# Zero rows at the region ends of a sorted mixture-of-experts stage: half of them moved to earlier blocks of the SyncE queue, their addresses read eight at a time

## The chip, the cores and the metric

One core of a Trainium2 chip runs the whole program. The time is device microseconds (us) of one execution, the median of the runs of one kernel. TensorE is PE, VectorE DVE, ScalarE ACT, GpSimd POOL, SyncE SP; "SPq" and "ACTq" are the instruction queues of SP and ACT as far as they issue transfers or read registers.

## What is computed

`x` is 64 graphs of 128 nodes with 128 features. A three-layer graph network is added to it, then a mixture of eight experts, of which every node takes its best two:

```python
x = x + gnn(layernorm(x), adj * adj, W1, W2, W3)         # relu between the layers
tokens = x.reshape(8192, 128)
t = layernorm(tokens)
probs = softmax(t @ router_w.T);  rw, re = top_k(probs, 2);  rw = rw / rw.sum(-1)
out = t
for e in range(8):
    out = out + combine[:, e] * (gelu(t @ w1[e] + b1[e]) @ w2[e] + b2[e])
return x + out
```

`combine` is a node's weight for expert `e`, zero for the six that it does not take.

## The kernel before

The program has two parts that overlap a little. For some 270 us it works through 16 groups of 512 nodes (tokens): graph network, second norm, router. The last group is later done "densely", all eight experts on all of its tokens. For the other 15 groups each token's row (normalised values, residual, two weights, its number: 260 floats, 1040 bytes) is written by POOL into a buffer in DRAM, `sorted_rows`, which has one region for each of the 28 possible pairs of experts. A region is a whole number of blocks of 128 rows, so the last block of a region is only partly filled. What follows a region's last token must hold the mark "no token", and so 128 rows of `empty_rows` are written behind each region's last row: 28 **fills** of 130 KB, whose row numbers are in `ends_int`, made by DVE (L747) after the 15th group and announced by the semaphore `ends_known`.

The second part runs 87 blocks (0 to 86) of 128 sorted rows. Two lists say where they lie: the first has blocks 0 to 24, full blocks that are known after 13 groups, the second has blocks 25 to 86. Only from block 33 (`SURE`) on can a block be a partly filled one.

The work of block j:

- SP reads the block's slot from the list into a register (L348, eight slots at a time), issues the load of its rows into `block_rows` (L385, 130 KB, 24 buffers) and the load of the pair's first weights into `block_up` (L390, 129 KB, 8 buffers). The second of these waits until ACT has done block j-8 (`block_hid_ready`). All of this is one instruction stream, in order. At block 33 it waits for all 28 fills (`ends_filled`).
- PE turns the rows (L1102, "the turn" of block j, two blocks ahead), multiplies by `block_up` (L1111, one block ahead), adds a bias (L1120) and multiplies by the second weights (L1124).
- ACT copies the turned rows out of PSUM (L950, "the turn-out", for block j+1) and then does the two Gelus of block j (L958, "the Gelu" below is the first of the pair).
- DVE weighs and adds (L821, L826), and POOL stores the 128 output rows, 64 KB, by an indirect transfer (L545).

At blocks 9, 18, 27 and so on PE and ACT also do one expert of the dense group (L1135, L1151, L969).

The fills are split. The first 14 are issued by ACT, two after the Gelus of each of blocks 12 to 18 (L1008). The other 14 are issued by SP, two behind the loads of each of blocks 25 to 31 (L397), just behind the first blocks of the second list. Each pair of fills is preceded by an instruction that reads two row numbers out of `ends_int` into registers (L355). The two queues know nothing of each other. The order on each engine is the order in which the code is written:

```python
if 0 <= j - EARLY < (FILLS[1][1] - FILLS[1][0]) // FILLS_AT_ONCE:     # SP; EARLY is 25
    sp.wait_ge(ends_known, 1)
    fill_ends(FILLS[1][0] + (j - EARLY) * FILLS_AT_ONCE)
```

Of the kernel before, what the change touches and what calls it, by code (L numbers as in the profile page):

```python
# [6 lines left out]
def gnn_moe_kernel(  # L7
# [34 lines left out]
    GROUPS, P, GF = x.shape  # L42
# [19 lines left out]
    EARLY = EARLY_GROUPS * T // P - (PAIRS - 1)  # L62
# [3 lines left out]
    AT_ONCE = 8  # L66
# [9 lines left out]
    DONE = 16  # L76
# [9 lines left out]
    DENSE_DOWN = 2  # L86
    FILLS = ((0, PAIRS // 2), (PAIRS // 2, PAIRS))
    FILLS_AT_ONCE = 2
    FILL_BEHIND = 12
    FAR = 2.0 * NOWHERE * P  # L90

    ctx = ExitStack()
    with ctx:
# [259 lines left out]
        def load_ends(engine, low, high):  # L353
# [3 lines left out]
                skip_runtime_bounds_check_because="a region's first row and at most TOKENS behind it")  # L357
            return values

        def dense_at(j, behind):  # L360

            e, off = divmod(j - behind - DENSE_FROM, DENSE_EVERY)
            return e if 0 <= e < E and off == 0 else None
# [10 lines left out]
        def _(sp):  # L374
# [16 lines left out]
                             pair_up[bass.ds(pair_of(slot), 1)].rearrange("o p h -> (o p) h")  # L391
                             ).then_inc(block_up_loaded[u], DONE)

            def fill_ends(low):

                for end in load_ends(mybir.EngineType.SP, low, low + FILLS_AT_ONCE):
                    sp.dma_start(sorted_rows[bass.ds(end, P), :], empty_rows[:]).then_inc(ends_filled, DONE)  # L397

            load_x(0)
            sp.dma_start(adj_sb[:], adj_t).then_inc(graph_loaded, DONE)  # L400
            sp.dma_start(w1_raw[:], gnn_w1).then_inc(w1_loaded, DONE)
# [19 lines left out]
                load_x(group)  # L421

            slots_at = ()
            for j in range(BLOCKS):
                if j == 0:
                    sp.wait_ge(nowhere_filled, DONE)
                    for group in range(EARLY_GROUPS - ROW_BUFS, EARLY_GROUPS):
                        sp.wait_ge(rows_placed[group % ROW_BUFS], rows_landed(group))
                    sp.wait_ge(list_ready, 1)
                if j == EARLY:  # L430
                    for group in range(SORTED - ROW_BUFS, SORTED):
                        sp.wait_ge(rows_placed[group % ROW_BUFS], rows_landed(group))
                    sp.wait_ge(list_ready, 2)
                if j == SURE:
                    sp.wait_ge(ends_filled, PAIRS * DONE)
                if chunk_of(j) is not None:
                    slots_at, chunk_at = load_slots(mybir.EngineType.SP, j), j
                load_block(j, slots_at[j - chunk_at])
                if j == BLOCKS - 2:
                    sp.wait_ge(dense_added, E)  # L440
                    sp.dma_start(out[(GROUPS - 1) * T:GROUPS * T].rearrange("(p b) f -> p b f", b=B),
                                 dense_sum[:]).then_inc(dense_stored, DONE)
                if 0 <= j - EARLY < (FILLS[1][1] - FILLS[1][0]) // FILLS_AT_ONCE:
                    sp.wait_ge(ends_known, 1)
                    fill_ends(FILLS[1][0] + (j - EARLY) * FILLS_AT_ONCE)
            sp.wait_ge(dense_stored, DONE)
            for r in range(BLOCK_BUFS):
                last = max(j for j in range(BLOCKS) if j % BLOCK_BUFS == r)
# [458 lines left out]
        def _(act):  # L907
# [86 lines left out]
            block_turn_out(0)  # L994
            block_turn_out(1)
            block_hidden(0)
            for j in range(1, BLOCKS):
                block_turn_out(j + 1) if j + 1 < BLOCKS else None
                block_hidden(j)
                if j == 5:  # L1000
                    turned(GROUPS - 1)
                if dense_at(j, 0) is not None:
                    dense_hidden(dense_at(j, 0))
                if 0 <= j - FILL_BEHIND < (FILLS[0][1] - FILLS[0][0]) // FILLS_AT_ONCE:
                    act.wait_ge(ends_known, 1)
                    low = FILLS[0][0] + (j - FILL_BEHIND) * FILLS_AT_ONCE
                    for end in load_ends(mybir.EngineType.Activation, low, low + FILLS_AT_ONCE):
                        act.dma_start(sorted_rows[bass.ds(end, P), :], empty_rows[:]).then_inc(ends_filled, DONE)  # L1008

        @block.tensor  # L1010
        def _(pe):
# [267 lines left out]
```

## Time and profile before

| | us |
|---|---|
| median of 3 runs | 414.29 |
| lowest, highest | 413.03, 414.93 |
| the profiled execution | 415.99 |
| its span, first to last instruction | 414.3 |

In the profiled execution PE is busy for 383.1 us (92% of the span), POOL for 236.3, DVE for 243.9 and ACT for 213.7; the granted clock is 0.982 on average. The chain of work that ended last gives 81% of the span to PE, 5% to DVE and 5% to SP's queue. All times below are us from the start of the span.

### The profile page before, as it was taken

The page shows a single profiled execution, that of the slowest core. Times are in us where ns is not written, and L with a number is a line of the kernel's source. Part 1 is how long each engine was busy: PE and PEld are TensorE (multiplying, and loading weights), DVE is VectorE, ACT ScalarE, POOL GpSimd, SP SyncE. Part 2 cuts the span into 40 slices and gives each one's busy share as a digit, 9 for nine tenths or more (in the row PEclk, how much of TensorE's full clock was granted, in tenths as well). Part 3 has the DMA queues.
Part 4 walks back from the last instruction along what each step waited for, and adds up shares of the span by engine and source line. Part 5 has one row for each costly group of instructions (what it writes and reads, how often), then busy time and mean ns, then how long its engine had stood idle before and what let it go on. Part 6 is the DMA issues. An engine that isn't in the chain of part 4 may idle for free.

```text
span 414.3 us, 9343 instructions
## 1 busy us (share of the span) xinstructions
PE 383.1 (92%) x2771; PEld 349.3 (84%) x2771; DVE 243.9 (59%) x1114; ACT 213.7 (52%) x511; POOL 236.3 (57%) x332
## 2 busy tenths in 40 slices
PE   5598999999999999999999999989779599999993
PEld 5487989989989989989989988867768599999892
DVE  1614367577577576576586566789535346656562
ACT  2244544544644644644644545365347366766671
POOL 5181245475575574474564563475776356766775
PEclk9989999999999999999999999999899989999997
DMA  6019212022022022022021011586798778888850
GB/s 207 6 56 318 69 25 79 13 66 78 14 65 77 6 74 68 11 78 63 17 78 53 0 54 39 161 260 193 214 300 228 202 223 265 243 241 228 235 145 0
DMA packets 42799, 49.24 MB, mean 119 GB/s; under 512 B 6865, under 2 KB 37266, under 8 KB 42747
## 3 DMA queue, kind: packets, MB, share of 16 engines
q1 hardware_dynamic: 35070, 34.84, 30.8%
q0 software_dynamic: 5664, 11.94, 8.0%
q10 hardware_dynamic: 2016, 1.86, 1.3%
q8 instruction: 23, 0.38, 0.4%
q14 instruction: 26, 0.21, 0.2%
HBM read 32.53 MB, written 17.85 MB: 122 GB/s over the span
## 4 chain that ended last, share of the span: by engine, by line
PE 81%; DVE 5%; SPq 5%; issue 3%; ACTq 1%; POOL 1%; ACT 1%; DMA 1%; POOLq 0%; DVEq 0%
PE chain_ps L1061 13%; PE pair_ps L1013 8%; PE pair_ps L1015 7%; PE pair_ps L1014 7%; PE pair_ps L1041 7%; PE pair_ps L1124 7%; PE h_ps L1111 7%; PE ax_ps L1022 3%; PE route_ps L1082 3%; PE h_ps L1031 3%; PE ax_ps L1102 2%; PE h_ps L1033 2%; PE h_ps L1032 2%; PE pair_ps L1120 2%; PE turn_ps L1074 1%
## 5 line engine op out<-in xcount | busy, mean ns | idle before, releaser
L545 POOL DMA_INDIRECT out_dram<-block_out,block_rows x87 | 85.4, 981 | 40.8 <-issue 21.5
L536 POOL DMA_INDIRECT sorted_rows<-rows,dest x60 | 58.8, 981 | 68.4 <-DVE dest L739 44.8
L934 ACT ACTIVATE h_t<-pair_ps 128x512 f32<-128x512 f32 x64 | 38.3, 598 | 86.9 <-PE pair_ps L1015 84.9
L1061 PE MATMUL chain_ps<-w_sb,h_t 128*128 128x128 f32 x512 | 67.5, 275 | 0.0
L1061 PEld LDWEIGHTS chain_ps<-w_sb,h_t 128*128 128x128 f32 x512 | 64.8, 191 | 2.8
L958 ACT ACTIVATE block_hid<-h_ps,block_up 128x128 f32<-128x128 f32 x174 | 54.3, 365 | 13.9 <-PE h_ps L1111 12.8
L821 DVE SCALAR_TENSOR_TENSOR block_sum<-pair_ps,block_rows 128x128 f32<-128x128 f32 x87 | 30.4, 350 | 48.6 <-PE pair_ps L1124 47.8
L1013 PE MATMUL pair_ps<-ah_hi,w_hi 128*128 128x512 f32 x128 | 55.3, 432 | 4.0 <-DVE a_lo L594 3.3
L1124 PE MATMUL pair_ps<-down_sb,block_hid 128*128 x348 | 55.4, 283 | 0.2 <-ACT block_hid L958 0.2
L1111 PE MATMUL h_ps<-block_xt,block_up 128*128 128x128 f32 x348 | 55.4, 283 | 0.0
L1015 PE MATMUL pair_ps<-ah_hi,w_lo 128*128 128x512 f32 x128 | 51.0, 398 | 0.0
L1014 PE MATMUL pair_ps<-ah_lo,w_hi 128*128 128x512 f32 x128 | 51.0, 398 | 0.0
L1111 PEld LDWEIGHTS h_ps<-block_xt,block_up 128*128 128x128 f32 x348 | 47.2, 197 | 2.2 <-issue 2.0
L1124 PEld LDWEIGHTS pair_ps<-down_sb,block_hid 128*128 128x128 f32 x348 | 46.8, 195 | 2.1 <-issue 0.6
L594 DVE TENSOR_TENSOR ax_lo<-ax_ps,ax_hi 128x512 fp32r<-128x512 f32 x16 | 11.1, 692 | 53.0 <-ACT ax_hi L919 53.0
L950 ACT ACTIVATE block_xt<-ax_ps 128x128 f32<-128x128 f32 x87 | 24.1, 276 | 34.5 <-PE ax_ps L1102 23.2
L500 POOL TENSOR_TENSOR rstd<-var,neg_half 128x4 f32<-128x4 f32 x32 | 33.1, 1033 | 2.5
L1102 PE MATMUL ax_ps<-ident,block_rows 128*128 128x128 f32 x87 | 25.0, 287 | 9.3 <-DMA block_rows<-sorted_rows 4.8
L826 DVE SCALAR_TENSOR_TENSOR block_out<-pair_ps,block_rows,block_sum 128x128 f32<-128x128 f32 x87 | 30.5, 351 | 3.1
L1013 PEld LDWEIGHTS pair_ps<-ah_hi,w_hi 128*128 128x128 f32 x128 | 24.6, 192 | 8.3 <-issue 3.4
L1041 PE MATMUL pair_ps<-a_t,h 128*128 128x128 f32 x256 | 31.6, 276 | 0.0
L498 POOL TENSOR_TENSOR var<-moments,eps 128x4 f32<-128x4 f32 x32 | 6.6, 208 | 43.0 <-DVE moments L583 42.8
(161 smaller groups left out, 737.4 us busy)
## 6 DMA issues: line engine op xcount, KB each, us to landing
block_rows<-sorted_rows SPq DMA_DIRECT2D x87, 130.0 KB, 2.9
block_up<-in_pair_up SPq DMA_DIRECT2D x87, 129.0 KB
x_sb<-in_x SPq DMA_DIRECT2D x16, 256.0 KB, 3.0
down_sb<-in_pair_down SPq DMA_DIRECT2D x1, 3584.0 KB, 15.5
sorted_rows<-empty_rows SPq DMA_DIRECT2D x15, 130.0 KB, 5.5
sorted_rows<-empty_rows ACTq DMA_DIRECT2D x14, 130.0 KB
out_dram<-block_out,block_rows POOLq DMA_INDIRECT x87, 3.2
sorted_rows<-rows,dest POOLq DMA_INDIRECT x60, 2.7
```

Of the source, the lines that this page charges most:

```text
L536: nc.gpsimd.indirect_dma_start(out=sorted_rows, out_offset=bass.IndirectOffsetOnAxis(ap=dest[group % 2][:, b:b + 1], axis=0), in_=rows[r][ ...
L545: nc.gpsimd.indirect_dma_start(out=out, out_offset=bass.IndirectOffsetOnAxis(ap=block_rows[r][:, ID_AT:ID_AT + 1].bitcast(u32), axis=0), i ...
L934: nc.scalar.activation(h2_t[:, j, :], pair_ps[j % 2][:], ACT.Relu).then_inc(h2_ready, 1)
L958: last = nc.scalar.activation(block_hid[j % 2][:, t * P:(t + 1) * P], block_hid_ps[j % 2][:, t * P:(t + 1) * P], ACT.Gelu, bias=block_up[u ...
L1013: nc.tensor.matmul(dst, w_hi, v_hi, start=start, stop=False)
L1014: nc.tensor.matmul(dst, w_hi, v_lo, start=False, stop=False)
L1015: return nc.tensor.matmul(dst, w_lo, v_hi, start=False, stop=stop)
L1041: last = nc.tensor.matmul(pair_ps[k][:, b * P:(b + 1) * P], h1[:, b, k * P:(k + 1) * P], a_t[:], start=True, stop=True)
L1061: last = nc.tensor.matmul(chain_ps[:, b * F:(b + 1) * F], h2_t[:, j, b * P:(b + 1) * P], w3_sb[:, j, :], start=(j == 0 and b == 0), stop=( ...
L1102: nc.tensor.transpose(block_xt_ps[:, 0:P], block_rows[r][:, 0:F], ident[:]).then_inc(block_turned, 1)
L1111: last = nc.tensor.matmul(block_hid_ps[j % 2][:, t * P:(t + 1) * P], block_up[u][:, t * P:(t + 1) * P], block_xt[j % 2][:], start=True, st ...
L1124: last = nc.tensor.matmul(y[:, t * F:(t + 1) * F], block_hid[j % 2][:, t * P:(t + 1) * P], down_sb[:, bass.ds(pair, 1), t * F:(t + 1) * F] ...
```

## The change

`FILL_BEHIND` becomes a pair: ACT's fills still start at block 12, and SP's start at block 17 where they stood behind block 25. A helper `fills_at` gives the regions of a block and, where a multiple of `AT_ONCE` (8) regions has been reached, the regions whose row numbers are to be read. So each queue reads twice: eight numbers, four blocks later the other six. The numbers wait in registers (`ends_at`) until their fill is issued. Which regions are filled by which queue, two at a block, and what a fill writes do not change.

```diff
-    FILL_BEHIND = 12
+    FILL_BEHIND = (12, 17)
...
+        def fills_at(which, j):
+            low, high = FILLS[which]
+            at = low + (j - FILL_BEHIND[which]) * FILLS_AT_ONCE
+            if not low <= at < high:
+                return (), None
+            read = (at, min(at + AT_ONCE, high)) if (at - low) % AT_ONCE == 0 else None
+            return range(at, min(at + FILLS_AT_ONCE, high)), read
...  SP, behind the loads of block j
-                if 0 <= j - EARLY < (FILLS[1][1] - FILLS[1][0]) // FILLS_AT_ONCE:
+                regions, read = fills_at(1, j)
+                if read is not None:
                     sp.wait_ge(ends_known, 1)
-                    fill_ends(FILLS[1][0] + (j - EARLY) * FILLS_AT_ONCE)
+                    ends_at.update(zip(range(*read), load_ends(mybir.EngineType.SP, *read)))
+                for q in regions:
+                    sp.dma_start(sorted_rows[bass.ds(ends_at.pop(q), P), :], empty_rows[:]).then_inc(ends_filled, DONE)
...  ACT, behind the Gelus of block j
-                if 0 <= j - FILL_BEHIND < (FILLS[0][1] - FILLS[0][0]) // FILLS_AT_ONCE:
+                regions, read = fills_at(0, j)
+                if read is not None:
                     act.wait_ge(ends_known, 1)
-                    low = FILLS[0][0] + (j - FILL_BEHIND) * FILLS_AT_ONCE
-                    for end in load_ends(mybir.EngineType.Activation, low, low + FILLS_AT_ONCE):
-                        act.dma_start(sorted_rows[bass.ds(end, P), :], empty_rows[:]).then_inc(ends_filled, DONE)
+                    ends_at.update(zip(range(*read), load_ends(mybir.EngineType.Activation, *read)))
+                for q in regions:
+                    act.dma_start(sorted_rows[bass.ds(ends_at.pop(q), P), :], empty_rows[:]).then_inc(ends_filled, DONE)
```

Below, "ISA" stands for the register arithmetic ahead of a transfer, and a changed line number is all that separates many rows.

SP before, from the loads of block 25: a read and two fills stand between the loads of every two blocks.

```order
L348 TENSOR_LOAD listed [waits rows_placed2,list_ready,rows_placed1,rows_placed0]
L385 ISA [waits block_stored1]
L385 DMA block_rows<-sorted_rows 128x260
L390 ISA [waits block_hid_ready]
L390 DMA block_up<-in_pair_up 128x258
L355 TENSOR_LOAD ends_int [waits ends_known]
L397 ISA
L397 DMA sorted_rows<-empty_rows 128x260
L397 ISA
L397 DMA sorted_rows<-empty_rows 128x260
L385 ISA [waits block_stored2]
L385 DMA block_rows<-sorted_rows 128x260
```

SP now, from the loads of block 17:

```order
L394 DMA block_rows<-sorted_rows 128x260
L399 ISA [waits block_hid_ready]
L399 DMA block_up<-in_pair_up 128x258
L355 TENSOR_LOAD ends_int [waits ends_known]
L453 ISA
L453 DMA sorted_rows<-empty_rows 128x260
L453 ISA
L453 DMA sorted_rows<-empty_rows 128x260
L394 ISA
L394 DMA block_rows<-sorted_rows 128x260
L399 ISA [waits block_hid_ready]
L399 DMA block_up<-in_pair_up 128x258
```

The fills moved eight blocks up, ahead of the loads of blocks 18 to 24, and behind block 25 none is left.

ACT before, from the first fills (behind block 12) on:

```order
L355 TENSOR_LOAD ends_int [waits ends_known]
L1008 ISA
L1008 DMA sorted_rows<-empty_rows 128x260
L1008 ISA
L1008 DMA sorted_rows<-empty_rows 128x260
L950 ACTIVATE block_xt<-ax_ps 128x128 [waits block_hid_product,block_turned]
L958 ACTIVATE block_hid<-h_ps,block_up 128x128 [waits block_y_product,block_hid_product]
L958 ACTIVATE block_hid<-h_ps,block_up 128x128
L355 TENSOR_LOAD ends_int [waits ends_known]
L1008 ISA
L1008 DMA sorted_rows<-empty_rows 128x260
```

ACT now, from the same place:

```order
L355 TENSOR_LOAD ends_int [waits ends_known]
L1018 ISA
L1018 DMA sorted_rows<-empty_rows 128x260
L1018 ISA
L1018 DMA sorted_rows<-empty_rows 128x260
L958 ACTIVATE block_xt<-ax_ps 128x128 [waits block_hid_product,block_turned]
L966 ACTIVATE block_hid<-h_ps,block_up 128x128 [waits block_y_product,block_hid_product]
L966 ACTIVATE block_hid<-h_ps,block_up 128x128
L1018 ISA
L1018 DMA sorted_rows<-empty_rows 128x260
L1018 ISA
```

The read stands ahead of the fills of block 12 and of block 16 alone; behind blocks 13, 14, 15, 17 and 18 it is gone.

## Rows read from the trace of the kernel before

**Rows 1.** Waits in 284 to 415, PE's (us in total, times, longest).

```profile
PE ax_ps L1102 <- DMA block_rows<-sorted_rows: 4.8, 5, 1.7
```

**Rows 2.** Waits in 264 to 415, SP's queue.

```profile
SPq L390 <- ACT block_hid L958: 12.2, 10, 2.2
SPq L348 <- DMA sorted_rows<-empty_rows: 1.2, 1, 1.2
```

**Rows 3.** Chain that ended last, 290 to 339 (start us, us, what).

```profile
299.31 0.39 ACTq L355
...
300.45 0.04 ACTq L1008
...
301.51 0.04 ACT block_xt L950
...
328.77 2.03 DMA block_rows<-sorted_rows
...
338.47 0.86 PE turn_ps L1135 x2
```

**Rows 4.** Timeline of ACT: start us, us, engine, line, work, count, idle before.

```profile
291.92 0.62 ACT L958 ACTIVATE block_hid<-h_ps,block_up 128x128 f32<-128x128 f32 x2 [0.17 <-PE h_ps L1111]
...
294.75 1.83 ACTq L1008 DMA_DIRECT2D sorted_rows<-empty_rows  x2
...
299.17 0.28 ACT L950 ACTIVATE block_xt<-ax_ps 128x128 f32<-128x128 f32 x1 [1.69 <-PE h_ps L1111]
...
308.08 0.62 ACT L958 ACTIVATE block_hid<-h_ps,block_up 128x128 f32<-128x128 f32 x2
...
337.95 0.63 ACT L958 ACTIVATE block_hid<-h_ps,block_up 128x128 f32<-128x128 f32 x2 [0.17 <-PE h_ps L1111]
...
340.11 0.63 ACT L958 ACTIVATE block_hid<-h_ps,block_up 128x128 f32<-128x128 f32 x2
...
362.71 0.62 ACT L958 ACTIVATE block_hid<-h_ps,block_up 128x128 f32<-128x128 f32 x2 [0.17 <-PE h_ps L1111]
```

**Rows 5.** Line L355 (ns min/median/max, first and last start).

```profile
L355 ACTq TENSOR_LOAD <-ends_int x7: 500/680/1249, 291.9 to 306.2; - x7
L355 SPq TENSOR_LOAD <-ends_int x7: 479/618/810, 304.9 to 324.1; - x7
```

**Rows 6.** Timeline of SP's queue: loads of blocks 17, 18, 26, 33 and 34.

```profile
286.18 0.33 SPq L390 DMA_DIRECT2D block_up<-in_pair_up  x1
...
289.43 0.33 SPq L390 DMA_DIRECT2D block_up<-in_pair_up  x1
...
307.35 0.35 SPq L385 DMA_DIRECT2D block_rows<-sorted_rows  x1
...
328.77 0.33 SPq L385 DMA_DIRECT2D block_rows<-sorted_rows  x1
...
329.85 0.33 SPq L385 DMA_DIRECT2D block_rows<-sorted_rows  x1
```

**Rows 7.** Stretches: us, engines busy, granted clock, DMA share, GB/s.

```profile
286.00:304.00 18.00, 14.08 (x94) 12.12 (x93) 10.18 (x47) 7.05 (x25) 12.66 (x13) 0.91 0.80 237
304.00:312.00 8.00, 6.92 (x56) 6.14 (x55) 3.96 (x13) 4.08 (x14) 5.63 (x6) 1.00 1.02 294
```

**Rows 8.** Timeline of PE: turns of blocks 33 and 34; PE alone in one stretch.

```profile
330.84 0.39 PE L1102 MATMUL ax_ps<-ident,block_rows 128*128 128x128 f32 x1 [0.69 <-DMA block_rows<-sorted_rows]
...
332.97 0.42 PE L1102 MATMUL ax_ps<-ident,block_rows 128*128 128x128 f32 x1
...
332.00:333.00 1.00, 1.00 (x7) 0.50 0.77 228
```

**Rows 9.** Timeline of DVE: the row numbers of the region ends.

```profile
281.25 0.16 DVE L747 CAST ends_int<-ends 1x28 uint32<-1x28 f32 x1
```

**Rows 10.** Timeline of POOL: stores of blocks 4 and 86.

```profile
291.19 0.98 POOL L545 DMA_INDIRECT out_dram<-block_out,block_rows  x1 [0.30 <-issue]
...
410.87 0.98 POOL L545 DMA_INDIRECT out_dram<-block_out,block_rows  x1 [0.30 <-issue]
```

More of the change, by code:

```diff
@@ L392, in load_block @@
                              ).then_inc(block_up_loaded[u], DONE)
-            def fill_ends(low):
-                for end in load_ends(mybir.EngineType.SP, low, low + FILLS_AT_ONCE):
-                    sp.dma_start(sorted_rows[bass.ds(end, P), :], empty_rows[:]).then_inc(ends_filled, DONE)
             load_x(0)
@@ L423, in _ @@
             slots_at = ()
+            ends_at = {}
             for j in range(BLOCKS):
@@ L996, in _ @@
             block_hidden(0)
+            ends_at = {}
             for j in range(1, BLOCKS):
```

## The prediction

> **What bounds the kernel now.** The shares of the whole span say PE, but the change touches 46 us of it, and there I read the waits, then the chain, then the queues. PE waits 4.8 us directly for rows of blocks [rows 1], which is only the visible part: the chain of waits runs through ACT's queue around 300 and through SP's from 302 to 329, and comes back to PE with the rows of block 33 [rows 3]. The pace is best read from the Gelus. Block 12 has its first at 291.92, block 19 at 308.08, block 36 at 337.95 [rows 4]. So blocks 12 to 18, behind which ACT issues its fills, take 16.16 us, or 2.31 each, and the 17 blocks from 19 to 36 take 29.87. Where nothing is filled, from block 37 (340.11) to block 54 (362.71), the same number of blocks with the same share of dense work takes 22.60 us, or 1.33 each [rows 4]. Hence two stages: **stage 1** (Gelu 12 to Gelu 19) is set by ACT's instruction stream, **stage 2** (Gelu 19 to Gelu 36) by SP's. Before stage 1 and behind stage 2 PE is the bound.
>
> Why ACT sets stage 1: from one turn-out to the next it takes 299.17 to 301.51, 2.34 us. The read of two row numbers begins 0.14 into that; the first instruction of the two fills follows at 300.45, and the next turn-out 1.06 later [rows 3, 4]. Why SP sets stage 2: from the rows of block 26 (307.35) to those of block 33 (328.77) it needs 21.42 us for seven blocks, 3.06 each, where two loads without a fill take 1.08 (328.77 to 329.85) [rows 6]. Its lead of eight blocks is used up by block 29, and PE then lives from one load to the next. At block 33 SP also waits 1.2 us for the last fills [rows 2].
>
> **Part 1: reads taken off ACT.** Seven reads become two. A read is not the execution time of ACT's arithmetic but a stop of its queue: 0.50 to 1.25 us, median 0.68 [rows 5]. The read at 299.31 begins while the turn-out of 299.17 (0.28 us) still runs and the Gelus are yet to come: the queue runs ahead of the arithmetic [rows 3, 4]. Without it I take 0.14 + 1.06 + 0.05 for the dispatch of the Gelus = 1.25 us for a block with fills, the value nearest to the row at 300.45; the other bound is that the fills would wait for the end of the Gelus (0.62), 0.17 + 0.62 + 1.06 = 1.85. Seven blocks are then four plain ones at 1.25 (5.0), block 18 with the dense expert at 1.25 + 0.9 (PE's product for it is 0.86 [rows 3]) = 2.15, and two with a read at 1.25 + 0.68 = 1.93 each (3.86; a read of eight numbers is one instruction too, I price it as one of two and allow up to 1.25). One pair of fills took 1.83 instead of about 0.88 [rows 4]; I keep this stall of 0.95, as I see no reason in the change for it to go. Sum 11.96. PE's clock stood at its half level for about 3.2 us of this stretch (a mean of 0.91 over 18 us [rows 7]); with a block at 2.13 us on that level (330.84 to 332.97 [rows 8]) against ACT's 1.25, a repeat would cost 1.3. I add 0.5. Stage 1: **12.5 us, a gain of 3.7**; bounds 11.0 (no stall, no low level) and 16.
>
> **Part 2: SP's fills gone from stage 2.** Seven reads and 14 fills leave the loads of blocks 25 to 31. SP then has 1.08 us of instructions for a block against 1.33 of PE's pace, and the wait of 1.2 at block 33 goes, the last fill being some ten blocks old. What is late next is PE itself: 22.60.
>
> **Part 3: where they now stand.** SP's queue behind block 17: the semaphore it waits for is ready at 281.4 [rows 9], the load of block 17 is issued at 286.18 [rows 6], so no wait. Queued behind each pair of fills are the loads of the next block. Fourteen fills cost 14 x 0.54 = 7.6 us of issue (1.08 for two, as for two loads [rows 6]) and two reads 1.3. SP stood idle for 12.2 us in all between 264 and 415 for the Gelus of eight blocks before, 2.2 of them at block 18 [rows 2, 6], most of them in just this place. By its instructions alone SP gets from 286.18 to the rows of block 25 in 8 x 1.08 + 7.6 + 1.3 + 0.8 for the list = 18.3, at 304.5. PE wants the turn of block 25 about 6 us behind Gelu 19 (five blocks at 1.33, less the half block by which a turn leads), and Gelu 19 is now at 291.92 + 12.5 = 304.4: at 310.4. In time by instructions.
>
> **The DMA engines** are the tighter cover. In 304 to 312, when both queues fill, their share is 1.02 at 294 GB/s [rows 7]. I take that as full. From 286.2 until the rows of block 25 must have come: eight blocks of loads (8 x 259 KB), 28 fills (3640 KB), some 15 stores (960 KB, one each 1.28 us [rows 10]), together 6672 KB or 6.83 MB. At 294 GB/s this is 23.2 us: ready at 309.4 plus up to a microsecond to arrive, for 310.4. Blocks 25 and on need 323 KB each, 1.12 us at that rate, against 1.33. So it just holds, with waits where it comes unevenly; I take **0.9 us**, bounds 0 and, at the 237 GB/s that 286 to 304 averaged [rows 7], 28.8 us or 315, thus 4.6. The Trainium skill ("DMA: Bandwidth & Descriptors", section "Issuing engines are not separate DMA queues") speaks against the change here: transfers started by different engines run on the same 16 DMA engines, so that starting them from two at once saves only issue time. The share of 1.02 bears it out. The same page ("Specifications") puts the limit of HBM for a core at about 358 GB/s; by that the 6.83 MB would take 19.1 us and the 0.9 would fall away.
>
> Stage 2: 22.60 + 0.9 = **23.5 us, a gain of 6.4**.
>
> **The sum.** 3.7 + 6.4 = 10.1; nothing behind Gelu 36 (337.95) changes, PE is back to back there. There is a floor: POOL's stores follow each other at best every 0.98 + 0.30 = 1.28 us; from block 4 at 291.19, 82 more put the last at 396.2, and with the 3.4 us from it to the end of the span (410.87 to 414.3) at 399.6 [rows 10]. POOL was behind in stage 1 and caught up thanks to the stalls; 14.7 is the most that can be gained. The span becomes 414.3 - 10.1 = 404.2. The profiled execution's span is the median of the runs within 0.01 (414.29), so I forecast a median of **404.2**.
>
> **Rivals.**
> *Full DMA engines.* The fills of SP and ACT fall together, and SP's loads queue behind its own fills. For it: the share of 1.02, and the rule above. Against it: the 1.2 us of slack just computed, and DMA time that is free before 292. Price: 4.6 in place of 0.9 in stage 2, at worst 407.9; with a repeated low level, 408.7.
> *The fills of ACT wait for its Gelus.* 1.85 in place of 1.25 for five blocks, 3.0 more in stage 1, but then the DMA engines have more time and the 0.9 goes: 404.2 + 3.0 - 0.9 = 406.3. Against it: nothing in the queue orders a transfer behind them.
> *Everything is hidden.* No stall, no low level, no DMA wait: stage 1 in 11.0, stage 2 in 22.6, or 401.8; the floor is 399.6.
> *Slower than before.* The fills ahead of blocks 18 to 24 starve PE early, PE's idle time drops its clock to the half level, and at that level a block takes 2.13 instead of 1.33 us [rows 8]. This eats the gain of 10.1 from 13 blocks at the half level on, that is some 27 us of it; the trace shows about 3 us of it at a time. With 16 blocks, 416.6.
> *The move doesn't take effect.* If SP stood at block 17 until the row numbers came, its fills would be where they were. They come 5 us ahead.
>
> **Chances.** The forecast (402.5 to 406) 0.55; full DMA engines 0.17; ACT's wait 0.06; everything hidden 0.16; slower 0.03; little or no change, 0.03. The range, 400.8 to 408.8, takes in the first four but for their edges. 0.5% (2 us) is about what a measurement of this kernel can tell from no change: faster by more 0.95, within 0.02, slower 0.03.
>
> **What would show it.** Part 1: turn-outs of ACT 1.2 to 1.3 us apart behind blocks 13 to 15, Gelu 19 near 304.4. Parts 2 and 3: rows of block 25 issued near 304.5 and of block 33 near 314, no wait for fills at block 33, PE's waits for rows under 1 us, Gelu 36 near 328. DMA: share near 1.0 from 292 to 309, and rows that take over 3 us to come. Wrong would be: Gelu 19 at 307 or later (part 1), or PE waiting for rows of blocks 22 to 26 by more than 2 us (part 3).

## Result and profile after the change

| | before | changed |
|---|---|---|
| median, us | 414.29 (413.03 to 415.35, 5 runs) | 410.13 (409.11 to 410.71, 5 runs) |
| profiled execution, us | 415.99 | 410.71 |
| its span, us | 414.3 | 409.0 |

The ratio is 0.9905, with a 95% interval of 0.9877 to 0.9934: faster by about 4 us, where 10.1 were forecast and 404.2 was expected. The sign was right, the size was not, and 410.13 lies above the range of 400.8 to 408.8.

Both stages moved in the forecast direction. The timeline of ACT in the changed kernel has the first Gelus of blocks 12, 13, 19 and 36 (the Gelus are now L966, the fills L1018), the rows that answer to [rows 4]:

```profile
291.76 0.62 ACT L966 ACTIVATE block_hid<-h_ps,block_up 128x128 f32<-128x128 f32 x2 [0.17 <-PE h_ps L1121]
...
293.93 0.36 ACT L966 ACTIVATE block_hid<-h_ps,block_up 128x128 f32<-128x128 f32 x1
294.01 0.34 ACTq L1018 DMA_DIRECT2D sorted_rows<-empty_rows  x1
294.18 0.37 ACT L966 ACTIVATE block_hid<-h_ps,block_up 128x128 f32<-128x128 f32 x1
...
295.57 0.65 ACTq L1018 DMA_DIRECT2D sorted_rows<-empty_rows  x1
...
296.37 1.24 ACTq L1018 DMA_DIRECT2D sorted_rows<-empty_rows  x1
297.72 0.28 ACT L958 ACTIVATE block_xt<-ax_ps 128x128 f32<-128x128 f32 x1 [1.61 <-issue]
...
298.99 0.28 ACT L958 ACTIVATE block_xt<-ax_ps 128x128 f32<-128x128 f32 x1 [0.48 <-PE h_ps L1121]
...
306.47 0.62 ACT L966 ACTIVATE block_hid<-h_ps,block_up 128x128 f32<-128x128 f32 x2
...
333.08 0.62 ACT L966 ACTIVATE block_hid<-h_ps,block_up 128x128 f32<-128x128 f32 x2 [0.17 <-PE h_ps L1121]
```

Stage 1 took 14.71 us (306.47 - 291.76) in place of 16.16, stage 2 26.61 in place of 29.87. The forecast had 12.5 and 23.5. The fill at 294.01 is issued between the two Gelus of its block, so fills do not wait for the Gelus, and from the turn-out at 297.72 to the next at 298.99 a block with two fills took 1.27 us, against the forecast 1.25. But the issues at 295.57 and 296.37 took 0.65 and 1.24 us where 0.34 is normal.

The timeline of SP's queue, with the loads of block 17 (the second one), 18, 22, 25 and 33 and some fills (L453), answers to [rows 6]:

```profile
286.74 0.33 SPq L399 DMA_DIRECT2D block_up<-in_pair_up  x1
289.09 0.90 SPq L453 DMA_DIRECT2D sorted_rows<-empty_rows  x2
290.17 0.35 SPq L394 DMA_DIRECT2D block_rows<-sorted_rows  x1
...
295.53 0.75 SPq L399 DMA_DIRECT2D block_up<-in_pair_up  x1
296.46 1.69 SPq L453 DMA_DIRECT2D sorted_rows<-empty_rows  x2
...
303.34 0.36 SPq L394 DMA_DIRECT2D block_rows<-sorted_rows  x1
...
311.24 0.33 SPq L394 DMA_DIRECT2D block_rows<-sorted_rows  x1
...
320.92 0.33 SPq L394 DMA_DIRECT2D block_rows<-sorted_rows  x1
```

The rows of block 33 are issued at 320.92 in place of 328.77, and behind block 25 SP needs 1.08 us for a block where it does not wait for a Gelu, as forecast. But block 25 is reached at 311.24, where the forecast had 304.5. The chain of waits tells why. At 286 it is in SP's queue, and it does not leave it until the issue of the rows of block 24; then it waits for them to land. Its pieces of over 0.7 us from there on, and the first of PE behind them, are:

```profile
287.13 1.80 SPq L355
...
295.53 0.75 SPq L399
...
296.46 1.15 SPq L453
...
298.90 0.87 SPq L399
...
299.82 1.92 SPq L355
...
303.94 0.75 SPq L399
...
305.41 0.76 SPq L453
...
308.40 0.73 SPq L348
...
309.30 4.35 DMA block_rows<-sorted_rows
...
314.11 0.87 PE h_ps L1121 x4
```

The two reads (L355) take 1.80 and 1.92 us where 0.65 was put down, issues take 0.75 to 1.15 in place of 0.35, and the chain has 4.35 us from the issue of the rows of block 24 to PE's use of them; [rows 3] had 2.03 for those of block 33. A per-line view of the two queues (ns min/median/max, first and last start) answers to [rows 5]:

```profile
L355 SPq TENSOR_LOAD <-ends_int x2: 1799/1860/1922, 287.1 to 299.8; - x2
L355 ACTq TENSOR_LOAD <-ends_int x2: 848/1339/1830, 291.8 to 299.1; - x2
```

By stretches (us, engines busy, clock, DMA share, GB/s, as in [rows 7]), the DMA engines are full from 292 to 312, and not full before that:

```profile
286.00:292.00 6.00, 5.58 (x41) 4.84 (x42) 5.39 (x32) 2.75 (x9) 3.66 (x4) 1.00 0.64 189
292.00:304.00 12.00, 8.80 (x65) 7.53 (x64) 5.45 (x18) 5.09 (x20) 8.99 (x10) 1.00 1.04 315
304.00:312.00 8.00, 5.57 (x41) 4.61 (x39) 3.81 (x12) 3.30 (x11) 5.68 (x6) 1.00 1.07 302
314.00:317.00 3.00, 3.00 (x16) 2.88 (x16) 1.05 (x3) 1.18 (x4) 0.98 (x1) 0.50 0.94 261
```

The last row is PE's clock at its half level behind the wait for the rows of block 23 (1.8 us, the only direct wait of PE for a load that is left, where [rows 1] had 4.8 in five). Those rows were issued at 306.35 and PE turned them at 312.27, so that landing took most of 5.9 us: SP's issue was late and the full DMA engines were slow, both at once.

How the loss divides between the stages is not the same in every execution. A second profile of the same changed kernel, taken with the later runs (below), has a span of 406.7 us. Its first Gelus of blocks 12, 19 and 36, and one stretch of it:

```profile
291.14 0.62 ACT L966 ACTIVATE block_hid<-h_ps,block_up 128x128 f32<-128x128 f32 x2 [0.17 <-PE h_ps L1121]
...
307.32 0.62 ACT L966 ACTIVATE block_hid<-h_ps,block_up 128x128 f32<-128x128 f32 x2
...
330.57 0.62 ACT L966 ACTIVATE block_hid<-h_ps,block_up 128x128 f32<-128x128 f32 x2 [0.17 <-PE h_ps L1121]
...
302.00:306.00 4.00, 3.90 (x14) 2.84 (x15) 1.06 (x4) 1.37 (x5) 3.09 (x4) 0.57 1.05 312
```

Here stage 1 took 16.18 us, as long as before, and stage 2 took 23.25, as forecast; the half level of PE's clock fell into stage 1. Both stages together took 41.3 us in the first profile and 39.4 in the second, where 46.0 were needed before and 36.0 were forecast. Common to both is SP's queue: the rows of block 25 are issued at 311.24 and at 309.64, behind a load of block 17 at 286.74 and at 285.74.

From block 36 on nothing changed: from its Gelu to the end of the span it is 76.3 us before and 75.9 now.

### The profile page after: what moved, and what is told of

Same layout as the page of the kernel before. It is cut to its first block, busy times and chain, and to the rows that moved or that the text cites. A ratio compares the mean times of both kernels' runs of the same rounds, so it can differ in the third digit from the quotient of the medians.

```text
span 409.0 us, 9333 instructions
## 1 busy us (share of the span) xinstructions
PE 381.1 (93%) x2771; PEld 348.3 (85%) x2771; DVE 243.9 (60%) x1114; ACT 213.6 (52%) x511; POOL 236.2 (58%) x332
## 4 chain that ended last, share of the span: by engine, by line
PE 84%; SPq 5%; DVE 4%; issue 2%; POOL 1%; DMA 1%; ACT 1%; POOLq 0%; DVEq 0%
PE chain_ps L1071 14%; PE pair_ps L1023 8%; PE pair_ps L1134 8%; PE h_ps L1121 8%; PE pair_ps L1024 7%; PE pair_ps L1025 7%; PE pair_ps L1051 7%; PE ax_ps L1032 3%; PE route_ps L1092 3%; PE h_ps L1041 3%; PE ax_ps L1112 2%; PE pair_ps L1130 2%; PE h_ps L1043 2%; PE h_ps L1042 2%; SPq L453 2%
## 5 line engine op out<-in xcount | busy, mean ns | idle before, releaser
L966 ACT ACTIVATE block_hid<-h_ps,block_up 128x128 f32<-128x128 f32 x174 | 54.4, 365 | 13.7 <-PE h_ps L1121 13.1
L1051 PEld LDWEIGHTS pair_ps<-a_t,h 128*128 128x128 f32 x256 | 29.9, 192 | 0.4 <-ACT h L932 0.4
```

Source lines behind the costliest of these rows:

```text
L966: last = nc.scalar.activation(block_hid[j % 2][:, t * P:(t + 1) * P], block_hid_ps[j % 2][:, t * P:(t + 1) * P], ACT.Gelu, bias=block_up[u ...
L1051: last = nc.tensor.matmul(pair_ps[k][:, b * P:(b + 1) * P], h1[:, b, k * P:(k + 1) * P], a_t[:], start=True, stop=True)
```

## The experiments

The forecast left two explanations for a small gain: the DMA engines are full (theory D), or the instruction queues of SP and ACT need longer than put down (theory Q), by the length of reads (R) or because two queues that issue at once hold each other up (C). Each run is timed against the kernel before on the same chip; ratios have their 95% interval. The profiles of single executions of one kernel differ by about 2 us (409.0 and 406.7 for the changed kernel), so verdicts rest on the ratios and the profiles serve for durations of one kind of instruction.

**The move alone.** Every pair of fills keeps its own read.

```diff
-            read = (at, min(at + AT_ONCE, high)) if (at - low) % AT_ONCE == 0 else None
+            read = (at, at + FILLS_AT_ONCE)
```

> The changed kernel with one part undone: SP's fills stand behind blocks 17 to 23, but every pair of fills has its own read of two row numbers, as in the kernel before (14 reads in place of 4). Theory Q (the instruction queues of ACT and SP are what the new stretch from Gelu 12 to Gelu 25 waits for; a read of six or eight numbers took 1.8 to 1.9 us on SP and 0.85 and 1.83 on ACT, one of two about 0.65): SP's reads cost 7 x 0.65 = 4.6 in place of 3.7, ACT's 4.6 in place of 2.7, so about as fast as the changed kernel or 1 to 2 us slower, 410 to 412 us. Theory D (the 16 DMA engines are full from 292 to 312, instructions don't matter): 410 us, the reads change nothing, share of the DMA engines still 1.0 from 292 to 312.

Measured: 409.43 us, ratio 0.9894 (0.9864 to 0.9924), as good as the whole change. Its seven reads on SP took 0.49 to 1.21 us each.

**The reads alone.**

```diff
-    FILL_BEHIND = (12, 17)
+    FILL_BEHIND = (12, 25)
```

> The other part alone: row numbers read eight and six at a time on both queues, SP's fills behind blocks 25 to 31 as before. Theory Q: ACT's stretch (Gelu 12 to Gelu 19) falls from 16.2 to about 13, SP's seven filled blocks need 2.16 us each and two reads of 1.9, 19 in place of 21.4; PE starves from block 28 on as before, and the total is 411 to 412 us. Theory D: the fills of ACT and SP still don't all fall together, the DMA engines stay below full except 304 to 310, and the gain is what the queues give, also 411 to 412; it tells the worth of the reads, and with the run of the move alone whether the two add up.

Measured: 413.13 us, ratio 0.9992 (0.9959 to 1.0025): nothing. Its profile shows the gain come and go. Gelu 19 stands at 305.60, 2.3 us earlier than before counted from Gelu 12, but Gelu 36 at 336.87, since the stretch from 19 to 36 is then 31.3 us: SP starves PE as before, and its two reads took

```profile
L355 SPq TENSOR_LOAD <-ends_int x2: 1287/1992/2697, 303.0 to 315.9; - x2
```

so 4.0 us in all, against 4.4 for the seven short ones of [rows 5]. With these two runs the change's gain is that of the move. "Eight at a time" bought nothing that could be measured.

**Twice the bytes.** Each fill writes 256 rows from a wider tile, with as many instructions and descriptors as before. SP's fills (ACT's are changed alike, and `empty_twice` is made like `empty_rows`):

```diff
-                    sp.dma_start(sorted_rows[bass.ds(ends_at.pop(q), P), :], empty_rows[:]).then_inc(ends_filled, DONE)
+                    sp.dma_start(sorted_rows[bass.ds(ends_at.pop(q), 2 * P), :].rearrange("(p k) w -> p (k w)", k=2), empty_twice[:]).then_inc(ends_filled, DONE)
```

> The changed kernel with each of the 28 fills writing 256 rows from a source with two rows to a partition: twice the bytes (260 KB each, 3.64 MB more in all), the same number of instructions and of descriptors. Theory D: 3.73 MB more at the 310 GB/s of the full stretch are 12 us more, nearly all of it in the path, 418 to 422 us. Theory Q: the issue of a transfer takes the queue the same time whatever it moves, so 410 to 412 us; if stalls of the issue (0.6 to 1.2 us in place of 0.35) come from full DMA engines they become more, and it is D.

Measured: 419.76 us, ratio 1.016 (1.0113 to 1.0207), 10 us above the changed kernel. Its stretches:

```profile
292.00:304.00 12.00, 8.00 (x52) 7.22 (x51) 5.11 (x17) 3.29 (x12) 8.95 (x11) 0.79 1.04 342
304.00:312.00 8.00, 6.67 (x26) 5.22 (x26) 1.93 (x6) 2.38 (x9) 3.81 (x4) 0.50 1.02 362
312.00:320.00 8.00, 6.65 (x50) 5.67 (x49) 3.39 (x11) 3.74 (x12) 2.92 (x3) 0.96 1.05 356
```

3.73 MB more at 350 GB/s are 10.7 us, about what was lost, and the engines stay full 8 us longer, to 320. So the added bytes are in the path. That they account for all 10 us is not shown: by the clock column PE stood at its half level for some 13.7 us of these stretches, against some 3.4 in the changed kernel. The issues grew longer too. One ACT issue after another, in its timeline:

```profile
298.69 1.10 ACTq L1023 DMA_DIRECT2D sorted_rows<-empty_twice  x1
...
299.95 2.10 ACTq L1023 DMA_DIRECT2D sorted_rows<-empty_twice  x1
```

Between 280 and 320 the two queues have 26 issues of over 0.4 us here, against 14 in the changed kernel, with the same instructions. So theory Q in its pure form, that an issue costs the queue the same whatever it moves, fell here. A single long issue proves little: the kernel before, with its bytes as they were and the DMA share at 0.77 in 312 to 316, has this one, with none of ACT's beside it:

```profile
314.18 1.63 SPq L390 DMA_DIRECT2D block_up<-in_pair_up  x1
```

**SP's fills from block 14.** `FILL_BEHIND = (12, 14)`.

> The changed kernel with SP's fills three blocks earlier, behind blocks 14 to 20 (row numbers are ready at 281.3, SP issues the loads of block 14 at 281 to 282). SP's fills then run ahead of ACT's for about three blocks, where the DMA share was 0.64 (286 to 292). Theory D: some 5 fills move from the full stretch to a free one, 5 x 0.42 = 2 us less, 408 us. Theory Q: SP's queue is ahead by the time it stood idle waiting for Gelus (up to 3 us at blocks 14 to 18), fewer pairs of issues collide with ACT's, 407 to 408 us. Both say faster; D wants the share at 1.0 for a shorter time, Q wants the issue stalls and the length of reads to fall. Slower than the changed kernel (over 411) would say that early fills delay the loads of blocks 15 to 20.

Measured: 409.15 us, ratio 0.990 (0.9871 to 0.993): the same as the changed kernel. Neither the gain of 2 us nor the loss appeared.

**One fill behind a block.**

```diff
-    FILLS_AT_ONCE = 2
+    FILLS_AT_ONCE = 1
-    FILL_BEHIND = (12, 17)
+    FILL_BEHIND = (9, 14)
```

> The changed kernel with one fill behind a block in place of two, on both queues: ACT behind blocks 9 to 22, SP behind blocks 14 to 27, numbers still read eight at a time. Same 28 fills, same bytes. Theory D (the DMA engines are full from 292 to 312; what the change gains is bounded by how early the 3.73 MB of fills start and by the share that stood free, 0.64 in 286 to 292): the fills start at 284, 7 us earlier on ACT, the free share is used, and ACT's cycle with one fill is 0.14 + 0.53 + 0.05, under PE's 1.11, so ACT no longer sets stage 1: Gelu 36 at 329 to 331 in place of 333.1, 406 to 408.5 us. Theory C (what costs is that both queues issue at once and stall each other): as many collisions, each costs less, 408 to 410 us.

Measured: 408.45 us, ratio 0.9881 (0.9837 to 0.9925). ACT no longer sets stage 1: it took 9.6 us in this profile. But stage 2 grew to 27.9, so most of what ACT gave was only moved to where the loads come late: 37.5 us for both stages, against 41.3 and 39.4 in the two profiles of the changed kernel. The interval overlaps that of the changed kernel.

**All fills on SP.**

```diff
-    FILLS = ((0, PAIRS // 2), (PAIRS // 2, PAIRS))
+    FILLS = ((0, 0), (0, PAIRS))
```

with SP's first fill behind block 14.

> All 28 fills on SP, two behind each of blocks 14 to 27, none on ACT. Theory C (both queues at once): no collisions are left, issues take 0.35 us, ACT runs at PE's pace; SP needs 2.16 us for each of 14 blocks and four reads, 37 us from 283, rows of block 28 issued at about 320, which PE wants at some 315: about 409 to 411 us. Theory D: from 283 to the rows of block 28 there are 14 x 259 KB, 3640 KB and 20 stores, 8.7 MB, 28 us at 310 GB/s, 311: the DMA engines are below full (share about 0.85) and SP's instructions are the bound, the same 409 to 411. Issue stalls over 0.4 us would tell: if they go, they came from two queues at once; if they stay, from full engines.

Measured: 413.72 us, ratio 0.9984 (0.996 to 1.0008): the gain is gone. PE's waits for loads are back:

```profile
PE ax_ps L1112 <- DMA block_rows<-sorted_rows: 6.9, 7, 1.7
```

This was 3 us worse than I expected. One queue did not issue 28 fills and the loads at PE's pace, even with nothing beside it, so the second queue is worth its collisions. PE's clock was at its half level for some 10 us in this profile, behind those waits, which is part of the loss. Issues over 0.4 us became few, 4 between 280 and 320, though the engines' share was also lower (0.87 to 0.90 in 292 to 312), so by itself it does not separate the two causes. Its four reads of row numbers, from places 0, 8, 16 and 24, were a surprise:

```profile
L355 SPq TENSOR_LOAD <-ends_int x4: 298/648/847, 282.6 to 315.6; - x4
```

**The halves swapped.** SP fills regions 0 to 13, ACT 14 to 27.

```diff
-    FILLS = ((0, PAIRS // 2), (PAIRS // 2, PAIRS))
+    FILLS = ((PAIRS // 2, PAIRS), (0, PAIRS // 2))
```

> The changed kernel with the two halves of the regions swapped: SP fills regions 0 to 13, ACT 14 to 27. Nothing else differs, so the time is that of the changed kernel, 409 to 411 us. It asks why the read of eight numbers took 1.80 us on SP (numbers 14 to 21) and 0.85 on ACT (0 to 7), and 1.83 to 1.92 of the last six on both, where the read of eight slots from another tile takes 0.54. If the place of the numbers does it, SP's first read falls to about 0.8 and ACT's first rises to 1.8; if the engine or the moment does it, SP's stays at 1.8 and ACT's at 0.85.

Measured: 408.72 us (two runs), ratio 0.9873 (0.9812 to 0.9934), not to be told from the changed kernel. The reads changed sides:

```profile
L355 SPq TENSOR_LOAD <-ends_int x2: 747/976/1206, 285.9 to 296.0; - x2
L355 ACTq TENSOR_LOAD <-ends_int x2: 2441/2478/2516, 291.1 to 299.8; - x2
```

Eight numbers from place 0 took 0.75 us on SP here and 0.85 on ACT in the changed kernel; eight from place 14 took 1.80 on SP there and 2.44 on ACT here. The place of the numbers decides here, and not the engine.

**Fewer weight bytes.** The loads of first weights of blocks 17 to 32 move 16 of 128 partitions.

```diff
-                sp.dma_start(block_up[u][:],
-                             pair_up[bass.ds(pair_of(slot), 1)].rearrange("o p h -> (o p) h")
+                some = 16 if 17 <= j < 33 else P
+                sp.dma_start(block_up[u][0:some, :],
+                             pair_up[bass.ds(pair_of(slot), 1), 0:some, :].rearrange("o p h -> (o p) h")
```

> The changed kernel, but the loads of the first weights of blocks 17 to 32 move 16 of the 128 partitions (the rest of the buffer keeps an older pair's weights, so those blocks are computed with other weights; the work of every engine is the same). 16 x 113 KB = 1.85 MB less in the same number of instructions. Theory D: 1.85 MB at 310 GB/s are 6 us of the full stretch; as ACT's own time for its fills becomes the bound before all of it is used, 3 to 5 us less, 405 to 407 us, with issue stalls shorter. Theory Q (instructions of the queues): no change, 409 to 411 us.

Measured: 408.86 us, ratio 0.9889 (0.9842 to 0.9935). The expected 3 to 5 us did not come, although the share fell:

```profile
304.00:312.00 8.00, 7.09 (x59) 6.50 (x59) 3.92 (x12) 4.76 (x16) 6.17 (x7) 1.00 0.85 247
312.00:320.00 8.00, 7.16 (x54) 6.04 (x54) 3.65 (x11) 4.98 (x17) 5.29 (x7) 1.00 0.65 169
```

So bytes alone are not the bound at their present number, while added bytes cost about their time. Theory D in its pure form fell too. Nor did the issues become shorter: 16 of over 0.4 us between 280 and 320, against 14 in the changed kernel.

**Aligned reads.** The second half of the numbers starts at place 16, and every read is one of eight from 0, 8, 16 or 24. So two things change at once: where the reads of the second half start, and that the two reads of six become reads of eight.

```diff
-        ends_int = sb("ends_int", [1, PAIRS], u32)
+        ends_int = sb("ends_int", [1, 4 * AT_ONCE], u32)
...
+            at = low if low < PAIRS // 2 else low + 2 * AT_ONCE - PAIRS // 2
...
-                ends_int[0:1, low:high], engines=[engine], min_val=0, max_val=(NOWHERE - 1) * P,
+                ends_int[0:1, at:at + AT_ONCE], engines=[engine], min_val=0, max_val=(NOWHERE - 1) * P,
...
-                    nc.vector.tensor_copy(ends_int[:], ends[0:1, :]).then_inc(ends_known, 1)
+                    nc.vector.tensor_copy(ends_int[0:1, 0:PAIRS // 2], ends[0:1, 0:PAIRS // 2])
+                    nc.vector.tensor_copy(ends_int[0:1, 2 * AT_ONCE:2 * AT_ONCE + PAIRS // 2],
+                                          ends[0:1, PAIRS // 2:]).then_inc(ends_known, 1)
```

> The changed kernel with the row numbers laid out so that every read of them is one of eight numbers from place 0, 8, 16 or 24 (the second half of the numbers starts at place 16, two places between are unused; DVE writes them in two pieces). Nothing else differs. Theory R (reads of eight from place 14 and reads of six are the slow ones, 1.2 to 2.5 us, those from 0, 8 and 16 take 0.53 to 0.85): SP's two reads fall from 3.7 to about 1.5 us and ACT's from 2.7 to 1.6; SP never waited between the loads of blocks 17 and 25, so its rows of block 25 come 2.2 us earlier, near 309, and the total 1 to 2.5 us, 407.5 to 409. Theory D (full DMA engines alone set the pace there): reads get short too, but the total stays within 0.5 us of the changed kernel, about 410.

Measured: 408.39 us, ratio 0.9867 (0.9844 to 0.9889), with reads of

```profile
L356 SPq TENSOR_LOAD <-ends_int x2: 758/1005/1252, 287.4 to 298.7; - x2
L356 ACTq TENSOR_LOAD <-ends_int x2: 987/1100/1212, 291.9 to 298.9; - x2
```

2.0 us in all on SP in place of 3.7 (4.5 in the second profile of the changed kernel). The changed kernel beside it on the same chip had 409.73 us:

> The changed kernel itself on the same chip as the three beside it, as their reference: 409 to 411 us, ratio to the kernel before 0.988 to 0.993.

Measured for that one: ratio 0.9909 (0.989 to 0.9927), the first measurement again. The aligned reads are 1.3 us faster in the medians, in the range expected by theory R; the two intervals touch.

**Aligned reads and one fill behind a block.** Both edits together.

> The aligned reads of the run before, together with one fill behind a block in place of two (ACT behind blocks 9 to 22, SP behind blocks 14 to 27). If the two gains add (1 to 2.5 us of the reads, 1 to 2 of one at a time): 405.5 to 407.5 us; if both only remove the same wait: 407.5 to 408.5. The best I expect of this family; PE's pace from block 12 on would allow 402.

Measured: 406.82 us, ratio 0.9842 (0.9813 to 0.9871), clear of the changed kernel's 0.989 to 0.9927: 2.9 us faster than it on the same chip, 7.1 faster than the kernel before. It is the fastest of the kernels that do all of the work.

**The two queues' fills apart in time.** `FILL_BEHIND = (19, 14)`.

> The changed kernel with the two queues' fills apart in time: SP's behind blocks 14 to 20 (issued from 283 to about 300), ACT's behind blocks 19 to 25 (issued from about 302 on). To be compared with the run that has SP's at 14 and ACT's at 12 (ratio 0.990). Theory C (the issues of two queues stall each other): stalls over 0.4 us fall from 4.5 us on SP and 1.8 on ACT to under 2 together, SP has the rows of block 25 issued at 307 or before in place of 311.6, and the total is 2 us or more below that run, 406 to 408 us. Theory D: the same bytes have less time left before block 33 must be loaded, SP waits at block 33 for ACT's last fill, 409 to 411 us. In both, the stretch from Gelu 19 now has the pace of ACT's fills, 1.25 us and the reads.

Measured: 411.76 us, ratio 0.9945 (0.9921 to 0.9968), slower than with ACT's fills from block 12 (0.990, 0.9871 to 0.993, so the intervals just overlap). Issues of over 0.4 us fell to 6 between 280 and 320, though the share was 1.01 to 1.04 from 304 on. That is what theory C has, and the rows of block 25 were issued at 307.57, 4.0 us earlier than in the run with ACT's fills from block 12. The time rose all the same, for the reason that theory D gave:

```profile
SPq L348 <- DMA sorted_rows<-empty_rows: 4.2, 1, 4.2
```

SP waits 4.2 us at block 33 for ACT's last fills. So parting the queues this way does not pay; what fewer collisions are worth without that wait, this run does not show.

**Both reliefs together.** The aligned kernel with the fewer weight bytes, and the one with one fill behind a block with them.

> Aligned reads and fewer weight bytes together: the aligned kernel (0.987 of the kernel before), in which the weight loads of blocks 17 to 32 move 16 of 128 partitions (those blocks are computed with other weights). Theory B (the queues' time and the DMA engines' time for blocks 17 to 25 are two bounds of nearly the same length, so that relieving one shows the other): each alone gave 0.4 to 1.3 us, both give more than the sum, 404 to 406 us. Theory Q (the queues alone): as the aligned kernel, 407.5 to 409. Theory P (what is left is PE's own pace and its low clock level): also 407.5 to 409, with no wait of PE for rows and SP waiting for Gelus.

> One fill behind a block on each queue, aligned reads, and the fewer weight bytes of the run beside it (so again other weights in blocks 17 to 32). The kernel without the last part takes 406.8 us with the DMA engines at a share of 1.04 from 292 to 304. Theory B: with 1.85 MB less they fall below full, and neither queue is a bound any more: 402.5 to 405 us, at most 1.5 us over what PE's pace and POOL's stores allow (402, 399.6). Theory Q: 406 to 407.5.

Measured: 407.09 us, ratio 0.9813 (0.9776 to 0.9849), and 406.19, ratio 0.9791 (0.9754 to 0.9828). Against the changed kernel's 0.9909, the bytes alone gave 0.0020, the reads alone 0.0042, both 0.0096, about 4 us. That is more than the sum of 0.0062, as theory B (two bounds side by side) wants, but the difference of 0.0034 is no larger than the intervals, so it is a lean and not a proof. Both kernels missed the times that theory B named (404 to 406, and 402.5 to 405). The second lies in the range of theory Q (406 to 407.5), the first just below it (407.5 to 409). Taking bytes away from the kernel with one fill a block gave 0.5%, and the intervals overlap.

## Why the prediction was wrong

*What bounds the kernel*: right. ACT set stage 1, SP set stage 2, PE the rest. The run of the reads alone confirms that stage 2 had to be freed before anything in stage 1 counted: its stage 1 was 2.3 us shorter and the kernel no faster. The move alone gained 4 us with a stage 1 of 16.15 us.

*Part 1, the cycle of ACT without a read*: right. 1.27 us from turn-out to turn-out (297.72 to 298.99) against 1.25, and the rival that has fills wait for Gelus is refuted by the fill between two Gelus at 294.01. What failed is "a read of eight numbers is one instruction too, I price it as one of two". The second read took 1.83 us, ACT's two together 2.7 in place of 1.4. And the stalls of issues were 2.0 us in place of the 0.95 that I carried over from before: issues of 0.70, 0.65, 1.24 and 0.80. Together that is 2.4 us, less the 0.5 for a low clock level, which did not occur in this stage: 1.9 of the 2.2 us by which the forecast of stage 1 was too short. In the second profile the low level did occur in it, and stage 1 was 3.7 us longer than forecast.

*Part 2, SP's queue once the fills are gone*: right. 1.08 us a block, and no wait for fills at block 33.

*Part 3, the fills at their new place*: this is the step that failed, "by its instructions alone SP gets from 286.18 to the rows of block 25 in 18.3". It took 24.5 us (286.74 to 311.24), and 23.9 in the second profile (285.74 to 309.64). The parts of the 24.5 are: eight blocks of loads 8.6 and 14 fills 7.6, as put down; two reads 3.7 in place of 1.3; list reads 1.4 in place of 0.8, as block 24 has one of its own; and 3.2 that is left over, nearly all of it in issues longer than 0.35 us, for which nothing was put down. With 6.2 us more of queue time the slack of 5.9 us between SP's 304.5 and PE's 310.4 was gone, and PE waited in the first profile. In the second Gelu 19 was itself 2.9 us behind the forecast, and PE waited 0.4 us.

*The DMA term*: its sign was right and its size too small. I took 0.9 us. Double bytes at 10 us for 3.73 MB show that the engines have little reserve in this stretch. My byte count was too low by what was in flight at 286, and by counting 15 stores where one each 1.28 us gives about 21 until the rows of block 24 landed at 313.7. It also took the rate of 294 GB/s from the first microsecond, while 286 to 292 moved only 189: ACT's first fill is issued at 292.77. The 1.2 us of slack that I held against the rival "full DMA engines" was 1.0 by the numbers beside it (310.4 - 309.4), and the microsecond for landing was still to come off, so there was none. The rival came nearest, at up to 408.7. The lower sum of 19.1 us at 358 GB/s did not come about: these stretches moved 302 to 315 GB/s at a share over 1.0.

The larger error was to treat queue time and DMA time as two separate checks, each of which "just holds". One acts on the other through the length of an issue. Of the changed kernel's 14 issues over 0.4 us, 9 overlap an issue of the other queue, as the pairs at 295.53 and 295.57 and at 296.46 and 296.37 do. They became few when one queue issued alone (4) or when the fills of the two were parted in time (6), and more with double bytes (26), but not fewer with less weight bytes (16). So it is the meeting of the two queues that goes with them first, and the load of the engines adds to it; full engines alone are not shown to do it.

*PE's clock*: the half level came for some 3 us behind the wait for the rows of block 23 (0.50 in 314 to 317). From the turn of block 24 (313.69) to that of 25 (315.84) and of 26 (317.62) it took 2.15 and 1.78 us, from there to the turn of block 27 (318.73) 1.11: about 1.7 us lost. With the direct wait of 1.8 that is 3.5 of the 4.0 us by which stage 2 stayed behind PE's pace of 22.60. The forecast had a low level as a possibility of stage 1 only.

The sum for the profiled execution: 2.2 us of stage 1 and 3.1 of stage 2 (26.6 against 23.5) are 5.3 too little; Gelu 12 was 0.2 earlier, and behind Gelu 36 it was 0.4 shorter; 404.2 becomes 409.0 to within the rounding. The median of 410.13 is 1.1 above this span. The forecast took the two as equal because they were so before, when the profiled execution was itself 1.7 us slower than the median; this time it was 0.6. So 4.8 of the 5.9 us missed are accounted for by the stages, and 1.1 by this.

The signs of being wrong were set too wide. Gelu 19 was to be at 307 or later (it came at 306.47, and at 307.32 in the second profile), or PE to wait over 2 us for the rows of blocks 22 to 26 (it waited 1.8, and 0.4). The signs of being right would have told more: the rows of block 33 came at 320.92 where 314 was named, Gelu 36 at 333.08 where 328 was. The 416.6 of the rival "slower than before" should be 417.0 (16 blocks at 0.8 us on top of 404.2), which changes nothing.

The Trainium skill ("DMA: Bandwidth & Descriptors", section "Issuing engines are not separate DMA queues") has transfers of different engines run on the same 16 DMA engines, so that two queues save only issue time. The shares of 1.04 and 1.07 and the cost of double bytes agree. But the issue time is worth having: with all fills on one queue the whole gain went (0.9984).

What stays open: how the remaining distance from 406.8 us to the roughly 402 of PE's pace (the prediction's 401.8 with nothing late) divides between issue stalls, full engines and the low clock level. No run removed the stalls while leaving the bytes and adding no other wait. Also not shown is why a read from place 14 costs more than one from 0, 8 or 16; that it does is shown on both engines.

## What to carry to other kernels

Moving work on a queue to where the queue "has time" is safe only if its new time is added up instruction by instruction with prices from a stretch that is as loaded as the new one will be; an issue that took 0.35 us by itself took 0.6 to 1.2 where both queues issued at once on full DMA engines. Two checks that both just hold, here the queue's and the DMA engines', leave no room for what one does to the other, here some 3 us of long issues. And before reading values in larger batches, look at where a batch starts: laying the numbers out anew cost four unused places and gave 1.3 us in the medians, where the batching gave nothing that could be measured.

## What the runs showed of the hardware

- The time of an instruction that reads several numbers from SBUF into registers depends on where they lie. Eight 4-byte numbers from places 0, 8, 16 or 24 of the tile took 0.5 to 1.25 us (1.70 with double bytes), from place 14 1.74 to 2.7 us, and four numbers from place 24 took 0.30. Six numbers, from place 8 or 22, took 1.2 to 2.8 us (4.3 with double bytes). The clearest pair is SP's first read in the two kernels with one fill behind a block, both at 282 us: 1.92 us from place 14, and 0.53 from place 16. The same reads are longer with double bytes, so load on the DMA engines lengthens a read too. The Trainium skill ("Runtime: NRT & Kernel Launch", section "Instruction fetch mechanics") puts this instruction, there loading registers from HBM, at about 200 ns for each register even in bulk. An estimate by that for eight numbers is 1.6 us; the 1.80 us from place 14 are near it, the 0.75 us from place 0 are not.
- The issue of a transfer is not a fixed cost of the queue. It took 0.33 to 0.36 us in most places. With both queues issuing at once and the DMA engines' share at 1.04 it took up to 1.24 us in the changed kernel, and 2.10 us with twice the bytes in each fill. Single long issues also occur with nothing of the other queue beside them: 1.63 us in the kernel before, 2.62 us in the kernel with one fill behind a block and fewer weight bytes. No run shows what makes those.
- On ACT a transfer is issued ahead of arithmetic that stands before it in the queue and has not finished: the fill at 294.01 between the Gelus of 293.93 and 294.18.
- A share of 1.0 of the DMA engines is not one rate: kernels whose transfers have rows of some 1040 bytes moved 286 to 340 GB/s in stretches with a share of 1.0 or more, and the one whose fills had their rows joined in pairs to 2080 bytes moved 342 to 362.
